# A statistics' row is stored from GpSimd's queue, behind its own low part, in place of SyncE's queue

## The chip, the core and the metric

The kernel runs on one core of a Trainium2 chip. The metric is device time in microseconds (us) of one execution; a time given for a kernel is the median of several runs. The profile belongs to one execution of its own. Engines are named as in the profile: PE (TensorE matmul), PEld (its weight load), DVE (VectorE), ACT (ScalarE), POOL (GpSimd), SP (SyncE). A "q" behind an engine's name (SPq, POOLq) marks what its queue does with DMAs.

## What is computed

64 clips of 10,240 samples go through an "audio tower", all in float32. Cut to what matters here:

```
h = relu(cnorm(conv(x, w0, stride 5)))     # 1 -> 128 channels, 2048 steps
h = relu(cnorm(conv(h, w1, stride 4)))     # 512 steps
h = relu(cnorm(conv(h, w2, stride 2)))     # 256 steps
h = relu(cnorm(conv(h, w3, stride 2)))     # 128 steps
f = h.T;  z = gelu(gelu(f @ m1 + b1) @ m2 + b2);  imp = sigmoid(z @ m3 + b3)
out = relu(cnorm(pool(imp, f)))            # 64 steps
out = out + attention(layernorm(out)); out = out + experts(layernorm(out))
```

`cnorm` subtracts the mean over the 128 channels at each time step and divides by their standard deviation. The reference's `conv` pads by reflection.

## The kernel before

The convolutions run in 19 rounds (`step(g, ...)`, g = 0 to 18). Round g does four clips of the second convolution (`conv1`, L1052, clips 4g to 4g+3) and, one and two rounds later, the same clips' third and fourth convolutions (`conv2` and `conv3`, L1077). The first convolution (`conv0`, L1034) of the next clip is laid in between `conv1`'s matmuls, one matmul at a time. Precision is kept by splitting each float32 operand into a high and a low part, so each product is three matmuls. The multilayer perceptron, pooling, attention and the experts follow from about 650 us on; the change does not touch them.

What `conv0` reads is prepared ahead, in four sets of 16 clips, one set for four rounds. The reciprocal standard deviation of `conv0`'s output follows from the input alone, so the kernel scales the input by it beforehand: 11 "statistics' rows" m for each set (10 taps and the bias), each 128 x 256. A row takes four steps: DVE scales it into `ps` (L798, 3 buffers), ACT writes its high part into `S` (L625, 4 slots), POOL its low part (the rest; `low`, L547), and a DMA stores both to `scratch` in device memory (`store`, L481). A whole set must be stored before the first of its clips is read back into `R` for `conv0` (`load`, L556 and L557, issued by POOL two clips ahead). ACT may reuse a slot of `S` only when the store of the row four before it has landed.

The first set is prepared before the rounds. The rows of the other three sets are made in the rounds just ahead, by the table `ROWS_AT`: in a round with g % 4 = 2, three rows at place 2 and two at place 4; in the round after it, three at place 0 and three at place 1. These are rounds 2 and 3, 6 and 7, 10 and 11. "Round 6" and "round 7" below stand for their kind, a "set" for such a pair, and a round without rows and without the variance's steps is called plain.

Every engine runs its own instructions in order and waits on semaphores. Three things share the queues around the change:

- POOL: behind each clip's share of rows comes `borders0` for the next clip: the read of `R` two clips ahead (L556, L557), then four one-column copies (L567) that fill the reflected borders of `A0`. `conv1` waits for these copies (`h0_pads`) at the 13th of its 24 matmuls, where the taps begin that reach over the border.
- SP: the stores of rows, the roots' stores (`roots<-rs`, L486) and the "wide" reads, which bring one row of inverse standard deviations to all 128 partitions (`RB<-roots`, L495). There are 7 wide reads for a round in 3 buffers, so the fourth waits for the first normalisation (`n_done`).
- The chain behind a wide read: DVE multiplies (`N`, L859), ACT scales and clips (`AF`, L673), DVE splits into high and low (`A`, L878 and L880), and `conv2` and `conv3` multiply.

```
for m, r in INNER_TAPS + BORDER_TAPS:
    if n < 12: pe.wait_ge(h0_low, clip * 4 + r + 1)
    elif n == 12: pe.wait_ge(h0_pads, clip * 4 + 4)
```

Of the kernel before, what the change touches and what calls it, by code (L numbers as in the profile page):

```python
# [6 lines left out]
F32 = mybir.dt.float32  # L7
# [7 lines left out]
P = 128  # L15
# [4 lines left out]
T0, T1, T2, T3 = 2048, 512, 256, 128  # L20
# [6 lines left out]
SET = P // CHUNKS  # L27
NSETS = B // SET
XW = STR0 * (CH - 1) + K0
NTAP = K0 + 1  # L30
# [65 lines left out]
def norms_before(g):  # L96
    return before(g, norm_tiles, 3)


def until(eng, sem, count):  # L100

    if isinstance(count, int) and count <= 0:
        return
    eng.wait_ge(sem, count)
# [294 lines left out]
def convolutions(nc, a, sb, s, bank):  # L399
# [11 lines left out]
    rstd_ready, scaled, high_ready, low_ready, rows_out = s.rstd_ready, s.scaled, s.high_ready, s.low_ready, s.rows_out  # L411
# [7 lines left out]
    scratch = nc.dram_tensor("scratch", (2 * NTAP, B * T0), F32, kind="Internal").ap()  # L419
# [21 lines left out]
    def row_slot(m):  # L441

        return S0[:, m % SR0] if m < NTAP else S[:, (m - NTAP) % SR]

    def row_out(m):
        return s.rows_out0[m % SR0] if m < NTAP else rows_out[(m - NTAP) % SR]

    def row_times(m):

        return m // SR0 if m < NTAP else (m - NTAP) // SR  # L450

    def rows_stored(eng, group):

        for m in range(NTAP * group, NTAP * (group + 1)):
            if m == NTAP * (group + 1) - 1 or row_out(m) not in [row_out(x) for x in range(m + 1, NTAP * (group + 1))]:
                eng.wait_ge(row_out(m), 16 * (row_times(m) + 1))

    def sync(sp):
        sp.dma_start(c0[:, :], a["c0"]).then_inc(c0_in, 16)

        x = a["xpad"]

        def load_x(group):
            if group:
                sp.wait_ge(scaled, NTAP * group)
            src = bass.AP(x.tensor, x.offset + group * SET * LPAD, [(LPAD, SET), (STR0 * CH, CHUNKS), (1, XW)])
            sp.dma_start(xs[:, :], src).then_inc(x_in, 16)

        load_x(0)

        tail = TAPROWS + 1
        for dst, src in ((w0[0:tail], a["w0"][0:tail]), (w0[tail:RROWS], a["w0"][TAPROWS:tail]),
                         (w0k[0:tail], a["w0k"][0:tail]), (w0k[tail:RROWS], a["w0k"][TAPROWS:tail])):
            sp.dma_start(dst, src).then_inc(const_in, 16)
        sp.dma_start(wraw[:, :, :], a["wconv"]).then_inc(w_in, 16)

        def store(m):
            group, k = divmod(m, NTAP)
            sp.wait_ge(low_ready, m + 1)
            rows = scratch[k:2 * NTAP:NTAP, group * SET * T0:(group + 1) * SET * T0]  # L480
            sp.dma_start(rows.rearrange("i (p t) -> p i t", p=P), row_slot(m).bitcast(F32)).then_inc(row_out(m), 16)  # L481

        def roots_stored(g):
            sp.wait_ge(rs_done, g)
            for turn in range(2):
                sp.dma_start(roots_of[turn * GS:(turn + 1) * GS, :], rs[turn:P:VROWS, :]).then_inc(roots_out, 16)  # L486

        def wide(g, n, tile):
            at = norms_before(g) + n
            group, turn = lane_of(tile)  # L490
            if n == 0:
                sp.wait_ge(roots_out, 32 * g)
            until(sp, n_done, at - NWIDE + 1)
            src = bass.AP(roots_of.tensor, roots_of.offset + (turn * GS + group) * T1, [(0, P), (1, T1)])
            sp.dma_start(RB[:, at % NWIDE, :], src).then_inc(wide_in[at % NWIDE], 16)  # L495

        for m in range(NTAP):
            store(m)
        rows_stored(sp, 0)
        sp.wait_ge(ones_out, 1)  # L500
        for clip in range(RSLOTS):
            for first, end, src in ((0, 2 * NTAP, 0), (2 * NTAP, TAPROWS, 0)):
                rows = scratch[src:src + end - first, clip * T0:(clip + 1) * T0]
                sp.dma_start(R[first:end, clip, :].bitcast(F32), rows).then_inc(s.r_first[clip], 16)
        load_x(1)

        def step(g, par):
            norms = list(enumerate(norm_tiles(g)))

            def rows(place):  # L510
                for m in rows_at(g, place):
                    store(m)

            def wides(first, end):
                for n, tile in norms[first:end]:
                    wide(g, n, tile)

            if g == NSETS * SET_GROUPS - SET_GROUPS:
                rows_stored(sp, NSETS - 1)
                for dst, name in ((raw1, "mlp1"), (raw2, "mlp2")):  # L520
                    sp.dma_start(dst, a[name]).then_inc(mlp_in, 16)
            rows(0)
            if has(g, "batch"):
                roots_stored(g)
            rows(1)
            wides(0, 3)
            rows(2)
            wides(3, 5)
            rows(3)
            wides(5, 7)  # L530
            rows(4)
            if g % SET_GROUPS == SET_GROUPS - 1 and set_at(g) + 1 < NSETS:
                load_x(set_at(g) + 1)

        each_iteration(sp, step)

    def gpsimd(pool):


        nc.gpsimd.memset(R[:, :, :].bitcast(F32), 1.0).then_inc(ones_out, 1)  # L540
        pool.wait_ge(ones_out, 1)

        def low(m):

            pool.wait_ge(high_ready, m + 1)
            at = row_slot(m)
            nc.gpsimd.tensor_tensor(at[:, 1, :], ps[:, m % 3, :], at[:, 0, :].bitcast(F32), ALU.subtract).then_inc(low_ready, 1)  # L547

        def load(clip):
            slot = clip % RSLOTS  # L550
            if clip % SET == 0:
                rows_stored(pool, clip // SET)
            if clip >= RSLOTS:
                pool.wait_ge(conv0_done, 4 * (clip - RSLOTS) + 4)
            src = scratch[:, clip * T0:(clip + 1) * T0]
            pool.dma_start(R[0:2 * NTAP, slot, :], src).then_inc(r_in[slot], 16)  # L556
            pool.dma_start(R[2 * NTAP:TAPROWS, slot, :], src[0:NTAP, :]).then_inc(r_in[slot], 16)  # L557

        def borders0(clip, slot):

            first = (clip + RSLOTS) % SET == 0
            if clip + RSLOTS < B and not first:
                load(clip + RSLOTS)
            waits_behind(pool, x_in, 16, (h0_low, clip * 4 + 4), (conv1_done, clip - 1))
            t = A0[:, slot]
            for (r, c), (r1, c1) in (((2, 0), (2, 1)), ((3, 0), (1, 1)), ((0, T1 + 1), (2, T1)), ((1, T1 + 1), (1, T1))):
                nc.gpsimd.tensor_copy(t[:, :, r, c:c + 1], t[:, :, r1, c1:c1 + 1].bitcast(F32))\  # L567
                    .then_inc(h0_pads, 1)
            if clip + RSLOTS < B and first:
                load(clip + RSLOTS)  # L570

        def borders(g, n, tile):
            level, s = tile
            if level == 3:
                return
            waits_behind(pool, x_in, 16, (al_done, splits_before(g) + n + 1))
            buf, w, c = (A1, T2, slice(s, s + 1)) if level == 1 else (A2, T3, slice(2 * s, 2 * s + 2))
            nc.gpsimd.tensor_copy(buf[:, :, 1, c, 0:1], buf[:, :, 1, c, 1:2].bitcast(F32)).then_inc(a_pads, 1)  # L578
            nc.gpsimd.tensor_copy(buf[:, :, 0, c, w + 1:w + 2], buf[:, :, 0, c, w:w + 1].bitcast(F32))\
                .then_inc(a_pads, 1)  # L580

        borders0(0, 0)

        def step(g, par):
            norms = tiles_of(g, norm_tiles, FULLN)
            for m in rows_at(g, 0):
                low(m)
            if has(g, "conv1"):
                for t in range(3):
                    borders0(g * 4 + (t + 1), (t + 1) % 2)  # L590
                    for m in rows_at(g, t + 1):
                        low(m)
            if has(g, "conv1") and not has(g, "next"):
                pool.wait_ge(mlp_in, 32)
                pool.wait_ge(conv0_done, B * 4)
                for k in range(KC):
                    nc.gpsimd.tensor_copy(W2[:, 0, k, :], raw2[:, k, :]).then_inc(s.w2_high, 1)
            for n in range(len(norms)):
                borders(g, n, norms[n])
            for m in rows_at(g, 4):  # L600
                low(m)
            if has(g, "next"):
                borders0(g * 4 + 4, 0)

        each_iteration(pool, step)
# [1426 lines left out]
def rows_at(g, place):  # L2032

    if set_at(g) >= NSETS:
        return []
    return [set_at(g) * NTAP + k for k in ROWS_AT.get((g % SET_GROUPS, place), ())]
# [6 lines left out]
def lane_of(tile):  # L2043

    return (tile[1], 0) if tile[0] == 1 else ({(3, 0): 0, (2, 0): 1, (2, 1): 2}[tile], 1)
# [83 lines left out]
```

## Time and profile before

| | |
|---|---|
| time, median of 3 runs (lowest to highest) | 1087.86 us (1086.12 to 1089.09) |
| profiled execution: its time, and its span | 1090.24 us, 1088.4 us |
| PE busy | 1024.2 us, 94% of the span |
| DVE, ACT, POOL busy | 733.9, 613.4, 325.8 us (67%, 56%, 30%) |
| rounds 6 and 7 (with rows) | 38.56 and 38.55 us each |
| a plain round (12) | 37.30 us |

The span is counted from the first to the last instruction, so the profiled execution's own time is a little longer. A round is read here from one variance matmul group (L1102) to the next. An engine's queueing DMAs is not in its busy share, except POOL's, which shows its DMA instructions as busy time.

### The profile page before, as it was taken

The page shows a single profiled execution, that of the slowest core. Times are in us where ns is not written, and L with a number is a line of the kernel's source. Part 1 is how long each engine was busy: PE and PEld are TensorE (multiplying, and loading weights), DVE is VectorE, ACT ScalarE, POOL GpSimd, SP SyncE. Part 2 cuts the span into 40 slices and gives each one's busy share as a digit, 9 for nine tenths or more (in the row PEclk, how much of TensorE's full clock was granted, in tenths as well). Part 3 has the DMA queues.
Part 4 walks back from the last instruction along what each step waited for, and adds up shares of the span by engine and source line. Part 5 has one row for each costly group of instructions (what it writes and reads, how often), then busy time and mean ns, then how long its engine had stood idle before and what let it go on. Part 6 is the DMA issues. An engine that isn't in the chain of part 4 may idle for free.

```text
span 1088.4 us, 16138 instructions
## 1 busy us (share of the span) xinstructions
PE 1024.2 (94%) x5100; PEld 795.9 (73%) x5100; DVE 733.9 (67%) x1652; ACT 613.4 (56%) x1159; POOL 325.8 (30%) x753
## 2 busy tenths in 40 slices
PE   6499999999999999999999998989999999899998
PEld 5378777777767877776777786657777777678887
DVE  6757777687786777777666777645334564699982
ACT  2345666566566566666656666644444343476765
POOL 1122244223343222333322230103000513387831
PEclk9699999999999999999999999999999999899998
DMA  2512245313435322434331321102000000122322
GB/s 67 170 31 70 63 134 148 80 43 99 106 91 152 89 55 75 127 107 147 96 82 54 85 79 50 50 13 101 2 1 1 1 2 1 55 62 67 85 75 54
DMA packets 62801, 78.09 MB, mean 72 GB/s; under 512 B 16393, under 2 KB 45100, under 8 KB 60220
## 3 DMA queue, kind: packets, MB, share of 16 engines
q1 hardware_dynamic: 57468, 60.20, 19.2%
q0 software_dynamic: 4960, 16.77, 6.2%
q8 instruction: 41, 0.67, 0.3%
q14 instruction: 44, 0.36, 0.1%
q10 hardware_dynamic: 288, 0.08, 0.0%
HBM read 54.51 MB, written 13.93 MB: 63 GB/s over the span
## 4 chain that ended last, share of the span: by engine, by line
PE 62%; DVE 17%; issue 6%; DMA 6%; ACT 5%; POOL 2%; SPq 1%; DVEq 0%; ACTq 0%; POOLq 0%
PE bank L1052 22%; PE bank L1457 18%; PE bank L1077 5%; DMA RB<-roots 4%; DVE N L859 3%; PE bank L1034 3%; DVE A L878 2%; PE bank L1102 2%; PE bank L1909 2%; DVE A L849 2%; DVE iv L957 2%; PE bank L1013 2%; PE bank L1470 1%; DVE ps L798 1%; DVE A L880 1%
## 5 line engine op out<-in xcount | busy, mean ns | idle before, releaser
L1052 PE MATMUL bank<-A,wc 128*128 128x512 f32 x1536 | 406.9, 399 | 1.9 <-DVE A L849 1.9
L1052 PEld LDWEIGHTS bank<-A,wc 128*128 128x128 f32 x1536 | 286.4, 189 | 78.5 <-issue 15.1
L849 DVE SCALAR_TENSOR_TENSOR A<-bank,A 128x512 fp32r<-128x512 f32 x256 | 171.1, 684 | 117.2 <-ACT A L641 115.1
L641 ACT ACTIVATE A<-bank 128x512 fp32r<-128x512 f32 x256 | 148.9, 598 | 93.1 <-PE bank L1034 89.9
L1457 PE MATMUL bank<-A,R 128*128 128x512 f32 x768 | 184.1, 395 | 4.7 <-ACT Y L1371 4.4
L1457 PEld LDWEIGHTS bank<-A,R 128*128 128x128 f32 x768 | 144.7, 189 | 40.3 <-ACT Y L1371 7.4
L1077 PE MATMUL bank<-A,wc 128*128 128x512 f32 x576 | 153.9, 402 | 15.1 <-DVE A L880 15.1
L1077 PEld LDWEIGHTS bank<-A,wc 128*128 128x128 f32 x576 | 105.8, 188 | 50.3 <-DVE A L880 26.4
L1034 PE MATMUL bank<-R,W 128*128 128x512 f32 x256 | 101.0, 399 | 20.9 <-DMA R<-scratch 20.9
L652 ACT ACTIVATE Y<-bank,bc 128x512 f32<-128x512 f32 x112 | 76.8, 686 | 73.7 <-PE bank L1052 49.3
L556 POOL DMA_DIRECT2D R<-scratch x62 | 33.1, 534 | 255.8 <-PE bank L1034 244.7
L1371 ACT ACTIVATE Y<-bank,cols 128x512 f32<-128x512 f32 x64 | 43.9, 688 | 110.6 <-PE bank L1457 110.6
L673 ACT ACTIVATE AF<-N,cols 128x512 f32<-128x512 f32 x96 | 79.2, 854 | 35.9 <-DVE N L859 35.5
L1415 DVE CAST A<-sq 128x512 fp32r<-128x512 f32 x64 | 31.6, 494 | 99.6 <-ACT sq L1371 99.5
L578 POOL CAST A<-A 128x2 fp32r<-128x2 f32 (+1 forms) x96 | 34.1, 355 | 178.3 <-DVE A L880 178.3
L859 DVE TENSOR_TENSOR N<-RB,Y 128x512 f32<-128x512 f32 x112 | 74.9, 686 | 17.1 <-DMA RB<-roots 17.0
L654 ACT ACTIVATE sq<-bank,bc 128x512 f32<-128x512 f32 x112 | 76.6, 684 | 0.0
L1034 PEld LDWEIGHTS bank<-R,W 128*128 128x128 f32 x256 | 48.9, 192 | 32.1 <-issue 20.9
L1586 POOL TENSOR_TENSOR sd<-sd,power 128x4 f32<-128x4 f32 (+1 forms) x48 | 45.6, 950 | 88.0 <-DVE sd L1700 88.0
L880 DVE TENSOR_TENSOR A<-AF,A 128x512 fp32r<-128x512 f32 x96 | 66.9, 697 | 3.3
L957 DVE RECIPROCAL iv<-vs 128x128 f32<-128x128 f32 x72 | 64.9, 929 | 0.6
L567 POOL CAST A<-A 128x2 fp32r<-128x2 f32 x256 | 47.1, 230 | 45.3 <-issue 37.9
(159 smaller groups left out, 1301.7 us busy)
## 6 DMA issues: line engine op xcount, KB each, us to landing
RB<-roots SPq DMA_DIRECT2D x112, 256.0 KB, 4.1
scratch<-S SPq DMA_DIRECT2D x44, 256.0 KB, 2.5
R<-scratch POOLq DMA_DIRECT2D x62, 176.0 KB, 3.4
GW<-wx SPq DMA_DIRECT2D x64, 129.0 KB, 2.2
R<-scratch POOLq DMA_DIRECT2D x62, 88.0 KB, 3.7
xs<-in_xpad SPq DMA_DIRECT2D x4, 642.5 KB, 6.2
wx<-in_wr SPq DMA_DIRECT2D x1, 2064.0 KB
out<-O SPq DMA_DIRECT2D x16, 128.0 KB, 2.0
```

Source lines behind the costliest of these rows:

```text
L641: nc.scalar.activation(A0[:, slot, 0, r, 1:T1 + 1], P0[r][:, :], ACT.Relu).then_inc(h0_high, 1)
L652: nc.scalar.activation(sums_of(par, tile), src[:, :], ACT.Identity, bias=bias)
L654: nc.scalar.activation(squares_of(par, tile), src[:, :], ACT.Square, bias=bias).then_inc(y_done, 1)
L673: nc.scalar.activation(dst, src, ACT.Relu, scale=cols[:, CG + level - 1:CG + level], bias=cols[:, CN + level - 1:CN + level]).then_inc(rel ...
L849: nc.vector.scalar_tensor_tensor(A0[:, slot, 1, r, 1:T1 + 1], P0[r][:, :], 0.0, A0[:, slot, 0, r, 1:T1 + 1].bitcast(F32), ALU.max, ALU.sub ...
L859: nc.vector.tensor_tensor(N[:, slot, :], RB[:, at % NWIDE, :], sums_of(1 - par, tile), ALU.mult)\
L880: nc.vector.tensor_tensor(lo, src, hi.bitcast(F32), ALU.subtract).then_inc(al_done, 1)
L957: nc.vector.reciprocal(iv[:, c], vs[:, c]).then_inc(iv_done, 1)
L1034: nc.tensor.matmul(P0[r][:, :], W0[:, :], R[:, slot, :].rearrange("p (e r q) -> p r e q", e=CHUNKS, r=4)[:, r], start=True, stop=True)\
L1052: mm = nc.tensor.matmul(conv_bank(g, s)[:, :], wc1[:, w, tap, :], A0[:, s % 2, x, r, o:o + T1], start=(n == 0), stop=(n == 23))
L1077: mm = nc.tensor.matmul(dst[:, :], wc23[:, wp, first + tap, :], buf[:, x, psi, cl, o:o + w], start=(n == 0), stop=(n == 11))
L1457: mm = nc.tensor.matmul(bank[z_bank(n)][:, :], lhs, rhs, start=(kc == 0 and at == 0), stop=(kc == depth - 1 and at == 2))
```

## The change

`store` takes the engine as an argument. For the first set, before the rounds, SP still stores. Inside the rounds POOL stores: each `low(m)` is followed by `store(pool, m)`, which waits until this low part is done and then issues the same DMA as before. SP's round keeps the roots' stores, the wide reads and the input's load.

```diff
+    def store(eng, m):
+        group, k = divmod(m, NTAP)
+        eng.wait_ge(low_ready, m + 1)
+        rows = scratch[k:2 * NTAP:NTAP, group * SET * T0:(group + 1) * SET * T0]
+        eng.dma_start(rows.rearrange("i (p t) -> p i t", p=P), row_slot(m).bitcast(F32)).then_inc(row_out(m), 16)
...
         for m in range(NTAP):
-            store(m)
+            store(sp, m)
...
-            rows(0)
             if has(g, "batch"):
                 roots_stored(g)
-            rows(1)
-            wides(0, 3)
-            rows(2)
-            wides(3, 5)
-            rows(3)
-            wides(5, 7)
-            rows(4)
+            wides(0, 7)
...
             norms = tiles_of(g, norm_tiles, FULLN)
-            for m in rows_at(g, 0):
-                low(m)
+            def rows(place):
+                for m in rows_at(g, place):
+                    low(m)
+                    store(pool, m)
+
+            rows(0)
             if has(g, "conv1"):
                 for t in range(3):
                     borders0(g * 4 + (t + 1), (t + 1) % 2)
-                    for m in rows_at(g, t + 1):
-                        low(m)
+                    rows(t + 1)
...
-            for m in rows_at(g, 4):
-                low(m)
+            rows(4)
```

On POOL, at the end of the first round with rows and the start of the one after it, the order before is this (L547 is the low part, L556 and L557 the read of `R`, L567 the border copies that `conv1` waits for):

```order
L547 TENSOR_TENSOR S<-ps,S 128x256 [waits high_ready] x2
L556 DMA R<-scratch 22x2048 [waits conv0_done]
L557 DMA R<-scratch 11x2048
L567 CAST A<-A 128x2 [waits conv1_done,h0_low,x_in]
L567 CAST A<-A 128x2 x3
L547 TENSOR_TENSOR S<-ps,S 128x256 [waits high_ready] x3
```

In the change, at the same place, with L536 for the low part, L462 for the store, L545 and L546 for the read and L556 for the border copies:

```order
L536 TENSOR_TENSOR S<-ps,S 128x256 [waits high_ready]
L462 DMA scratch<-S 128x2x256 [waits low_ready]
L536 TENSOR_TENSOR S<-ps,S 128x256 [waits high_ready]
L462 DMA scratch<-S 128x2x256 [waits low_ready]
L545 DMA R<-scratch 22x2048 [waits conv0_done]
L546 DMA R<-scratch 11x2048
L556 CAST A<-A 128x2 [waits conv1_done,h0_low,x_in]
L556 CAST A<-A 128x2 x3
L536 TENSOR_TENSOR S<-ps,S 128x256 [waits high_ready]
L462 DMA scratch<-S 128x2x256 [waits low_ready]
```

A store, with a wait for the low part just ahead of it, now stands behind each low part, and so ahead of the next read of `R` and the next border copies.

On SP, the same two rounds before (L481 the row's store, L486 the roots' stores, L495 the wide reads):

```order
L495 DMA RB<-roots 128x512 [waits n_done] x2
L481 DMA scratch<-S 128x2x256 [waits low_ready] x3
L495 DMA RB<-roots 128x512 [waits n_done] x3
L481 DMA scratch<-S 128x2x256 [waits low_ready] x5
L486 DMA roots<-rs 4x512 [waits rs_done]
L486 DMA roots<-rs 4x512
L481 DMA scratch<-S 128x2x256 [waits low_ready] x3
L495 DMA RB<-roots 128x512 [waits n_done,roots_out]
```

And in the change:

```order
L495 DMA RB<-roots 128x512 [waits n_done] x5
L486 DMA roots<-rs 4x512 [waits rs_done]
L486 DMA roots<-rs 4x512
L495 DMA RB<-roots 128x512 [waits n_done,roots_out]
L495 DMA RB<-roots 128x512 [waits n_done] x6
```

The eleven stores are gone from between the wide reads; nothing else on SP moved.

## Rows read from the trace of the kernel before

**Rows 1.** Page, part 1; waits (us, times, longest) of rounds 6-7, then 12-13.

```profile
PE 1024.2 (94%) x5100; PEld 795.9 (73%) x5100; DVE 733.9 (67%) x1652; ACT 613.4 (56%) x1159; POOL 325.8 (30%) x753
...
PE bank L1077 <- DVE A L880: 3.0, 4, 1.3
...
PE bank L1077 <- DVE A L880: 0.8, 2, 0.4
```

**Rows 2.** Busy time by stretch: rounds 6, 7 and plain round 12.

```profile
274.24:312.80 38.56, 36.79 (x163) 28.00 (x162) 30.02 (x49) 24.74 (x44) 11.45 (x34) 1.00 0.33 90
312.80:351.35 38.55, 37.33 (x168) 28.14 (x170) 28.60 (x46) 25.64 (x46) 17.23 (x50) 1.00 0.56 156
...
509.71:547.01 37.30, 36.90 (x166) 28.05 (x170) 25.30 (x41) 23.21 (x39) 10.93 (x36) 1.00 0.32 80
```

**Rows 3.** Timeline of PE, round 6 (start, us, instruction, idle before and releaser).

```profile
291.49 7.61 PE L1052 MATMUL bank<-A,wc 128*128 128x512 f32 x32
...
303.70 0.97 PE L1077 MATMUL bank<-A,wc 128*128 128x512 f32 x3 [1.31 <-DVE A L880]
```

**Rows 4.** Timeline of PE, round 7.

```profile
315.89 1.32 PE L1052 MATMUL bank<-A,wc 128*128 128x512 f32 x5
...
319.36 0.40 PE L1034 MATMUL bank<-R,W 128*128 128x512 f32 x1
...
322.40 1.33 PE L1052 MATMUL bank<-A,wc 128*128 128x512 f32 x5
...
328.94 1.32 PE L1052 MATMUL bank<-A,wc 128*128 128x512 f32 x5
...
341.93 0.96 PE L1077 MATMUL bank<-A,wc 128*128 128x512 f32 x3 [0.74 <-DVE A L880]
```

**Rows 5.** Timeline of POOL, round 6.

```profile
291.34 2.60 POOL L547 TENSOR_TENSOR S<-ps,S 128x256 fp32r<-128x256 f32 x3 [3.84 <-ACT S L625]
293.90 0.55 POOL L556 DMA_DIRECT2D R<-scratch  x1
...
294.93 0.94 POOL L567 CAST A<-A 128x2 fp32r<-128x2 f32 x4
```

**Rows 6.** Timeline of POOL, round 7.

```profile
314.84 0.55 POOL L567 CAST A<-A 128x2 fp32r<-128x2 f32 x4
315.35 2.12 POOL L547 TENSOR_TENSOR S<-ps,S 128x256 fp32r<-128x256 f32 x3
...
321.33 0.56 POOL L567 CAST A<-A 128x2 fp32r<-128x2 f32 x4 [2.55 <-issue]
323.92 2.37 POOL L547 TENSOR_TENSOR S<-ps,S 128x256 fp32r<-128x256 f32 x3 [2.03 <-ACT S L625]
```

**Rows 7.** POOL's DMAs (ns: min/median/max); a group that waits for its forerunner.

```profile
L556 POOL DMA_DIRECT2D R<-scratch x62: 525/525/739, 45.5 to 626.2; - x62
L557 POOL DMA_DIRECT2D R<-scratch x62: 497/497/525, 46.2 to 626.8; - x62
...
L1272 POOL TENSOR_SCALAR cs_less_n<-cs_less_n 128x520 f32<-128x520 f32 x16 | 12.4, 777 | 1.4
```

**Rows 8.** Timeline of SP, round 6, then round 7.

```profile
292.58 1.75 SPq L481 DMA_DIRECT2D scratch<-S  x3
294.88 6.38 SPq L495 DMA_DIRECT2D RB<-roots  x4
...
326.84 1.50 SPq L481 DMA_DIRECT2D scratch<-S  x3
```

**Rows 9.** Timeline of DVE, round 6, then round 7.

```profile
295.77 0.43 DVE L878 CAST A<-AF 128x512 fp32r<-128x512 f32 x1 [0.32 <-ACT AF L673]
...
300.22 0.69 DVE L859 TENSOR_TENSOR N<-RB,Y 128x512 f32<-128x512 f32 x1 [1.63 <-DMA RB<-roots]
...
338.45 0.69 DVE L859 TENSOR_TENSOR N<-RB,Y 128x512 f32<-128x512 f32 x1 [1.22 <-DMA RB<-roots]
```

**Rows 10.** POOL's smaller read, us to landing: the page's median; 292 to 303 us.

```profile
R<-scratch POOLq DMA_DIRECT2D x62, 88.0 KB, 3.7
...
R<-scratch POOLq DMA_DIRECT2D x1, 88.0 KB, 5.3
```

More of the change, by code:

```diff
@@ L475, in sync @@
         sp.dma_start(wraw[:, :, :], a["wconv"]).then_inc(w_in, 16)
[L477 to L481, printed above, removed]
         def roots_stored(g):
@@ L508, in step @@
             norms = list(enumerate(norm_tiles(g)))
-            def rows(place):
-                for m in rows_at(g, place):
-                    store(m)
             def wides(first, end):
```

## The prediction

> **What bounds the kernel now.** The busy shares come first: PE works 94% of the span and no other engine 70%, so a change counts only where it makes PE wait or ends a wait of PE [rows 1]. The table by stretch then shows where there is something to win or lose. Rounds 6 and 7, which make rows, take 38.56 and 38.55 us; the plain round takes 37.30. So the rows cost about 1.25 us a round, six times: 7.6 us in all, and that is the most that could be won [rows 2].
>
> PE's waits say what that is. In rounds 6 and 7 PE waits four times, 3.0 us, at `conv2` for DVE's split; in two plain rounds 0.8 us [rows 1]. The largest of the four are 1.31 us in round 6 and 0.74 in round 7, both ahead of `conv2`'s first half [rows 3, 4]. The remaining 0.95 stands ahead of its second halves; I give half to each round: 1.77 us of waiting in round 6, 1.21 in round 7. DVE in turn waited there for a wide read, 1.63 and 1.22 us [rows 9].
>
> Is SP's order to blame? In round 6 the three stores occupy SP from 292.58 to 294.33; the wide read behind them starts at 294.88, when the normalisation that it waits for is done [rows 8]. So the store's place in the queue does not hold it; only its bytes do, and those stay. In round 7 three stores, 1.50 us, stand right ahead of the wide reads, partly while the roots' stores land [rows 8].
>
> The last view is POOL beside PE, since every store is to go ahead of border copies for which `conv1` waits. In round 6 PE has 32 matmuls in a row from 291.49: 8 that end one clip and 24 of the next. They start 0.233 us apart ((7.61 less the last one's 0.39) / 31), so the 13th of the second clip, the 21st of the row, starts at 291.49 + 20 x 0.233 = 296.15 [rows 3]. POOL's border copies for it end at 294.93 + 0.94 = 295.87 [rows 5]. The slack is 0.28 us. In round 7 the corresponding matmul is the second of the five from 315.89, so 316.12 [rows 4], and the copies end at 315.39: slack 0.73 [rows 6]. The next two clips' need points are 322.63 and 329.17 by the same count [rows 4].
>
> **What a store costs POOL.** No row shows this store on POOL. Its nearest are POOL's reads of `R`: 525 ns with 22 rows, 497 with 11 [rows 7]. The store has 2 x 128 = 256 pieces of 1 KB. If pieces cost nothing, it takes as long as a read: d = 0.53 us, the lower end. If 11 more pieces add 28 ns each time, 2.55 ns a piece, it takes 0.497 + 245 x 0.00255 = 1.12 us; I take this, as it is what the two rows say about pieces. Twice that slope gives 1.75, my upper end (all 525 ns proportional to pieces would be 6.1 us, which the pair contradicts). Behind the low part there is also a wait for its end; POOL's instruction in the same position, which waits for its forerunner, idles 1.4 us in 16, 0.09 each [rows 7]. So each store adds 0.09 + d = 1.21 us ahead of what follows on POOL: the next low part, the read of `R`, the border copies, 33 times.
>
> The Trainium skill (DMA: Bandwidth & Descriptors, Latency and other measured facts) puts the first byte of a DMA from GpSimd at about 1 us, against 0.6 from SP, for the cores' work on descriptors. By an estimate that takes this 1 us as d, the sum below would be +4.7 us and the time 1092.5; no run here has yet shown such a store.
>
> **Round 6.** Low parts end where the read now begins, 293.90; three stores add 3.63, so the read starts at 297.53 [rows 5]. The read's two DMAs take 1.03 and the copies 0.56 (their time where nothing disturbs them [rows 6]): 299.12. PE needs them at 296.15, so it waits 2.97 us, where it did not wait before. This wait is not all lost: PE arrives later at `conv2`, whose split does not depend on it, and the old 1.77 us of waiting vanish. Net +1.20.
>
> **Round 7.** Two stores lie ahead of the next copies: 2 x 1.21 = 2.42 less the slack of 0.73 leaves PE waiting 1.69; both sides begin 1.20 later, which cancels. The copies end at 315.39 + 1.20 + 2.42 = 319.01. Then come three low parts, 2.12, with three stores, 3.63, a read, 1.03, and copies, 0.56 [rows 6]: 326.35. PE needs them at 322.63 + 1.20 + 1.69 = 325.52 and waits 0.83 more; before, the copies there idled 2.55 us for DVE, which was the cover. The third trio, 2.37 + 3.63 + 0.56, ends at 332.91, against a need at 329.17 + 3.72 = 332.89: just covered, and uncovered for any larger d. The 1.21 us of waiting at `conv2` vanish again. Net 1.69 + 0.83 - 1.21 = +1.31.
>
> **The sum.** A set costs 1.20 + 1.31 = 2.5 us, three sets 7.5 us. Removing 33 issues from SP counts nothing: SP has no compute, and its wide reads' landing matters only while PE waits for splits, which it then no longer does. Moved DMA bytes are the same. The profiled execution, 1090.24 us with a span of 1088.4, would become 1097.8; the median shown, 2.4 us lower, becomes 1095.4 us, +0.7%. Eight stores of a set stand ahead of a copy that is late, so each 0.1 us in d moves a set by 0.8 and the whole by 2.4 us; break-even is at d = 1.12 - 2.5/8 = 0.81.
>
> **Rivals.**
> *Cheap stores and earlier wide reads, so not slower.* With d = 0.53 the copies are late by 1.20 us in round 6 (3 x 0.62 less 0.28, less 0.38 as the copies move to a quieter spot) and by 0.51 in round 7, and in time for the second trio. Both are under the waits that they replace, 1.77 and 1.21. If the splits come when they came, the time stays 1087.9; if the wide reads land sooner, as no store precedes them in SP's queue, PE gains up to 0.57 + 0.70 a set, 3.8 us: 1084.1. For it speaks that DVE waits 1.63 and 1.22 us for wide reads [rows 9]; against it, that 256 pieces would have to cost what 22 do. It decides below d = 0.81.
> *`R` arrives late.* In round 7 the reads follow the stores on POOL's own queue. `conv0` of the clip after next starts at 319.36 [rows 4], 3.24 us after the need point, and the smaller read is issued 1.08 before the copies end, so it has 4.32 us to land. It takes 3.7 in the median but took 5.3 in the busy stretch of round 6 [rows 10]. At 5.3, PE waits 0.98 more, twice a set: +5.9, 1101.3.
> *DVE holds POOL's stores.* Beside DVE's work in round 6 the four border copies took 0.94 us, elsewhere 0.55 [rows 5, 6]; the stores would lie over two of DVE's casts, the first at 295.77, 0.43 us each [rows 9]. If a store stands still during each, a set pays 0.86 and the whole 2.6: 1098.0. The Trainium skill (SBUF — State Buffer, SBUF: two separate sides) states that mechanism: GpSimd writes a DMA's descriptors through a port pair that VectorE's faster copy modes lock, and its advice is to issue from SP or ACT; by that rule this rival holds, and the slower copies agree with it, while no row shows a held DMA.
> *A dear store*, d = 1.75: 0.63 above the value taken, on eight stores of a set, and the third trio is late too, 3 x 0.63: 6.9 a set, 20.8 in all, 1116.
>
> **How the numbers follow.** The forecast, 1095.4 with 1091 to 1100 (d from 0.95 to 1.3), gets 0.42; cheap stores 0.24, of which half gain; late `R` 0.15; DVE's hold 0.10; a dear store 0.09. Times within 0.3%, 3.3 us, can't be told from no change here. Faster is half of the cheap case, 0.12; same is its other half and a little of the forecast's lower edge, 0.15; slower is the rest, 0.73. The range leaves out the better half of the cheap case and most of the dear one: 1086 to 1108.
>
> **What would show it.** In the profile after, a POOL group `scratch<-S`, 33 times, at about 1.12 us a piece; new PE waits of `conv1` for POOL's `A` (the border copies) of about 3 us in round 6, 1.7 and 0.8 in round 7; the waits at `conv2` for DVE's split in those rounds nearly gone; rounds 6 and 7 of about 39.8 us, plain rounds unchanged at 37.3. The prediction is wrong if the store takes under 0.8 us, if the need points are later than counted (PE then shows no wait for the copies), or if PE shows waits for `R`.

## The result, and the profile after

The changed kernel takes 1112.31 us (median of 5 runs, 1110.76 to 1114.75), against 1087.86 for the kernel before in the same runs: a ratio of 1.0225, with a 95% interval from 1.0209 to 1.0242. The forecast was 1095.4 with a range to 1108. The sign of the loss was forecast and its place in part; its size was not: +24.5 us where +7.5 was worked out.

The page's first line after shows the same work on PE plus 6.5 us of busy time, and 33 more instructions on POOL, the stores [rows 1]:

```profile
PE 1030.7 (93%) x5100; PEld 800.1 (72%) x5100; DVE 736.0 (66%) x1652; ACT 615.5 (55%) x1159; POOL 357.4 (32%) x786
```

PE's waits, whole span (us in all, times, longest). In the changed kernel L1043 is `conv1`, L556 the border copies, L1068 `conv2`, L871 DVE's split:

```profile
PE bank L1043 <- POOL A L556: 26.6, 12, 4.3
PE bank L1025 <- DMA R<-scratch: 20.8, 1, 20.8
PE bank L1068 <- DVE A L871: 5.9, 11, 1.7
```

The first row is new: before, PE waited for no border copy in these rounds. The third was 15.1 us in 22 before. The second stands before the rounds and was there before (20.9).

Busy time by stretch: rounds 6 and 7, plain round 12, and within round 6 the wait and what follows it (the row's last columns are the granted clock, the DMA share and GB/s):

```profile
279.98:322.32 42.34, 38.28 (x164) 29.26 (x163) 31.33 (x49) 25.12 (x44) 14.76 (x37) 0.96 0.32 82
322.32:363.47 41.15, 37.24 (x163) 27.95 (x163) 28.16 (x46) 25.65 (x45) 23.88 (x58) 1.00 0.52 145
533.51:570.79 37.28, 36.88 (x166) 28.06 (x164) 25.30 (x41) 23.25 (x39) 10.97 (x36) 1.00 0.30 80
302.10:306.15 4.05, 0.00 (x0) 0.00 (x0) 3.67 (x7) 1.61 (x3) 3.75 (x9) 0.98 0.92 273
306.15:310.52 4.37, 4.37 (x12) 3.49 (x13) 3.35 (x6) 0.69 (x1) 2.33 (x8) 0.63 0.66 169
```

In the trace before, the variance groups that bound these rounds start at 274.17, 313.01 and 351.28, a little beside the bounds in [rows 2], so rounds 6 and 7 took 38.84 and 38.27 us there. Round 6 grew by 3.50 us and round 7 by 2.88, the plain round not at all. The last row holds something new: 12 matmuls take 4.37 us, at a granted clock of 0.63. That is a mean over both levels: 0.50 (1.2 GHz) from 306.15 to 309.00, then 1.00 (2.4 GHz) from 309.50 on. The stretch before it is the 4.05 us in which PE stood still.

The timeline of PE after shows all four places of a set, and the first and the last place of the third set (start, us, instruction, idle before and releaser):

```profile
306.15 4.53 PE L1043 MATMUL bank<-A,wc 128*128 128x512 f32 x12 [4.05 <-POOL A L556]
...
327.01 1.18 PE L1043 MATMUL bank<-A,wc 128*128 128x512 f32 x4 [1.44 <-POOL A L556]
...
334.60 1.20 PE L1043 MATMUL bank<-A,wc 128*128 128x512 f32 x4 [0.87 <-POOL A L556]
...
348.75 3.08 PE L1043 MATMUL bank<-A,wc 128*128 128x512 f32 x12 [1.59 <-POOL A L556]
...
470.51 5.49 PE L1043 MATMUL bank<-A,wc 128*128 128x512 f32 x12 [4.06 <-POOL A L556]
...
517.11 4.61 PE L1043 MATMUL bank<-A,wc 128*128 128x512 f32 x12 [4.27 <-POOL A L556]
```

Behind a wait of 1.59 us 12 matmuls take 3.08 us; behind 4.05, 4.06 and 4.27 they take 4.53, 5.49 and 4.61 (and 4.61 behind the 4.09 of the first set). Over the three sets round 6 waits 4.09, 4.05 and 4.06, and the last copies of round 7 make PE wait 1.60, 1.59 and 4.27.

POOL's timeline after shows why, first in round 6, then at the end of round 7's share (L536 low part, L462 store, L545 read of `R`, L556 border copies):

```profile
297.16 1.20 POOL L536 TENSOR_TENSOR S<-ps,S 128x256 fp32r<-128x256 f32 x1 [3.84 <-ACT S L616]
298.66 0.78 POOL L462 DMA_DIRECT2D scratch<-S  x1 [0.30 <-POOL S L536]
299.46 0.75 POOL L536 TENSOR_TENSOR S<-ps,S 128x256 fp32r<-128x256 f32 x1
...
302.79 0.73 POOL L462 DMA_DIRECT2D scratch<-S  x1 [0.30 <-POOL S L536]
303.52 0.55 POOL L545 DMA_DIRECT2D R<-scratch  x1
...
304.58 1.52 POOL L556 CAST A<-A 128x2 fp32r<-128x2 f32 x4
...
339.21 0.73 POOL L462 DMA_DIRECT2D scratch<-S  x1 [0.30 <-POOL S L536]
...
345.34 0.55 POOL L545 DMA_DIRECT2D R<-scratch  x1 [4.84 <-DMA scratch<-S]
...
347.44 1.26 POOL L556 CAST A<-A 128x2 fp32r<-128x2 f32 x4
```

Each store follows a wait of 0.30 us for its own low part and takes about 0.74. The four copies take 1.52 us here, 0.94 before [rows 5]. In round 7 the set's last store, issued at 339.21, holds up the read of `R` until 345.34: POOL's read waits for the whole set to have landed, and the last border copies stand behind that read. The DMA view of the stretch of that store (KB each, median us to landing):

```profile
scratch<-S POOLq DMA_DIRECT2D x1, 256.0 KB, 5.5
```

On SP the wide reads now begin before that store is issued. Before, the three last stores stood ahead of all wide reads [rows 8]:

```profile
338.46 11.74 SPq L495 DMA_DIRECT2D RB<-roots  x7
```

The loss adds up: PE's new waits 26.6 us; four groups of 12 matmuls behind the waits of 4 us and more, 4.61 + 4.53 + 5.49 + 4.61 less 4 x 3.08, 6.9 us; less the waits at `conv2` that vanished, 15.1 - 5.9 = 9.2. That is 24.3 of the 24.5 us between the spans (1112.9 and 1088.4); read by rounds, the six with rows take 24.9 us more and all the rest together 0.4 less, so 0.6 us of the rounds' growth is not in this sum.

### The profile page after: what moved, and what is told of

Its sections match the earlier page's. It is cut to its first block, busy times and chain, and to the rows that moved or that the text cites. A ratio compares the mean times of both kernels' runs of the same rounds, so it can differ in the third digit from the quotient of the medians.

```text
span 1112.9 us, 16138 instructions
## 1 busy us (share of the span) xinstructions
PE 1030.7 (93%) x5100; PEld 800.1 (72%) x5100; DVE 736.0 (66%) x1652; ACT 615.5 (55%) x1159; POOL 357.4 (32%) x786
## 4 chain that ended last, share of the span: by engine, by line
PE 67%; DVE 12%; POOL 8%; issue 6%; ACT 4%; DMA 3%; SPq 0%; DVEq 0%; ACTq 0%; POOLq 0%
PE bank L1043 24%; PE bank L1448 17%; PE bank L1068 8%; PE bank L1025 4%; PE bank L1093 3%; POOL S L536 2%; DVE N L850 2%; PE bank L1900 2%; POOL scratch L462 2%; DMA scratch<-S 2%; DVE A L869 2%; PE bank L1461 1%; PE bank L1004 1%; ACT AF L664 1%; POOL A L556 1%
## 5 line engine op out<-in xcount | busy, mean ns | idle before, releaser
L1043 PE MATMUL bank<-A,wc 128*128 128x512 f32 x1536 | 416.4, 405 | 28.5 <-POOL A L556 26.6
L1043 PEld LDWEIGHTS bank<-A,wc 128*128 128x128 f32 x1536 | 290.2, 192 | 110.6 <-POOL A L556 31.7
L1068 PE MATMUL bank<-A,wc 128*128 128x512 f32 x576 | 152.9, 404 | 5.9 <-DVE A L871 5.9
L1068 PEld LDWEIGHTS bank<-A,wc 128*128 128x128 f32 x576 | 108.1, 190 | 37.5 <-DVE A L871 11.6
L545 POOL DMA_DIRECT2D R<-scratch x62 | 33.2, 535 | 259.9 <-PE bank L1025 243.4
L567 POOL CAST A<-A 128x2 fp32r<-128x2 f32 (+1 forms) x96 | 31.7, 330 | 172.6 <-DVE A L871 172.3
L871 DVE TENSOR_TENSOR A<-AF,A 128x512 fp32r<-128x512 f32 x96 | 66.9, 697 | 3.3
L869 DVE CAST A<-AF 128x512 fp32r<-128x512 f32 x96 | 42.7, 444 | 39.1 <-ACT AF L664 39.1
```

What stands on the lines that cost most here:

```text
L869: nc.vector.tensor_copy(hi, src).then_inc(ah_done, 1)
L871: nc.vector.tensor_tensor(lo, src, hi.bitcast(F32), ALU.subtract).then_inc(al_done, 1)
L1043: mm = nc.tensor.matmul(conv_bank(g, s)[:, :], wc1[:, w, tap, :], A0[:, s % 2, x, r, o:o + T1], start=(n == 0), stop=(n == 23))
L1068: mm = nc.tensor.matmul(dst[:, :], wc23[:, wp, first + tap, :], buf[:, x, psi, cl, o:o + w], start=(n == 0), stop=(n == 11))
```

## Experiments

Each ratio is against the kernel before in the same series of runs: 1088.78 us for e1 to e4, 1089.65 for e5 to e8. Times of different series can be a microsecond or two apart for that reason alone.

**Stores behind the copies (e1).** The obvious cure, if POOL's order is all: the same stores by POOL, each group behind the next border copies.

```diff
                 for m in rows_at(g, place):
                     low(m)
-                    store(pool, m)
+                    waiting.append(m)
...
     (behind the four border copies)
+            flush()   # store(pool, m) for all that wait
```

> All 33 stores stay on GpSimd, but each group of them is issued behind the next border copies instead of ahead of them. Theory 1 (the loss is PE's wait for border copies that stand behind the stores): the PE waits for GpSimd's copies, 26.6 us in the changed kernel, go to under 2 us, and the time returns to 1084 to 1089 us. Rival (a store from GpSimd costs by itself, through its descriptor work beside VectorE or its transfers): the same number of stores with the same bytes, so at least 1105 us.

Measured: 1117.86 us, ratio 1.0268 (1.0235 to 1.0301), and in five of its six runs slower than the slowest of the change (1114.75). Busy time by stretch, rounds 6 and 7:

```profile
280.52:318.64 38.12, 37.15 (x164) 28.08 (x163) 30.11 (x49) 25.09 (x44) 13.17 (x37) 1.00 0.32 92
318.64:366.25 47.61, 39.86 (x163) 29.24 (x162) 28.53 (x46) 25.28 (x45) 22.36 (x58) 0.93 0.44 126
```

Round 6 is cured, even 0.72 under the kernel before (38.84). So there the stores' place ahead of the copies was all. Round 7 is worse. Timeline of POOL, then of PE, in it:

```profile
338.24 2.16 POOL L462 DMA_DIRECT2D scratch<-S  x3
345.76 0.55 POOL L545 DMA_DIRECT2D R<-scratch  x1 [5.36 <-DMA scratch<-S]
```

```profile
349.59 5.02 PE L1050 MATMUL bank<-A,wc 128*128 128x512 f32 x12 [4.90 <-POOL A L562]
```

The stores are cheap where they stand (0.72 us each, no wait ahead), but the last three are issued among the wide reads and land 5.4 us later (median); the read of `R` waits for them and takes the border copies with it. Besides, ACT waits up to 3.71 us for a slot of `S` to be stored, and PE waits 9.7 us in 15 at `conv1` for DVE (1.9 in 3 before); that the one leads to the other was not tried apart. My theory that POOL's time ahead of the copies explains the whole loss fell with this run.

**Round 6's three stores alone (e2).** POOL stores the three rows of round 6's place 2, SP the other eight at their old places.

```diff
+POOLED = ((2, 2),)
...
+                    if (g % SET_GROUPS, place) in POOLED:
+                        store(pool, m)
```

> GpSimd stores only the three rows of place 2 in rounds 2, 6 and 10; SyncE stores the other eight of a set where it did before. Theory 1: the round-6 term alone is left: a wait of 4.05 us, 12 matmuls behind it that take 1.6 us more than at full clock, less the 1.77 us at conv2 that it replaces: 3.8 to 3.9 us a set, so 1099.5 us. Rival (round 7's stores, the store's landing and the read behind it, make most of the loss): about 1090 us.

Measured: 1101.55, ratio 1.0112 (1.0074 to 1.0150). PE's waits, then its timeline in round 6:

```profile
PE bank L1065 <- POOL A L576: 12.2, 3, 4.1
```

```profile
304.17 5.49 PE L1065 MATMUL bank<-A,wc 128*128 128x512 f32 x12 [4.05 <-POOL A L576]
```

The three waits of round 6 come back as they were, and the slow matmuls behind them, with eight stores on SP. These are 12.2 of the 24.5 us, and they do not depend on POOL's stores in round 7.

**All but the last three (e3).** POOL stores eight rows of a set, SP the last three ahead of its wide reads.

```diff
-POOLED = ((2, 2),)
+POOLED = ((2, 2), (2, 4), (3, 0))
```

> GpSimd stores eight rows of a set, SyncE the last three (round 7, place 1), where it did before. Theory 1 with its third part (the last copies of round 7 wait behind a read that waits for the last store to land, 1.6, 1.6 and 4.3 us in the three sets, the last with 1.6 us of slow clock): those waits go, 9 us less than the changed kernel: 1103 us. Rival (the last copies are late only because GpSimd is late altogether): they stay late by over half, 1108 us or more.

Measured: 1105.45, ratio 1.0142 (1.0103 to 1.0182).

```profile
PE bank L1065 <- POOL A L576: 19.1, 9, 4.1
```

Against the change 7.5 us of waiting in 3 are gone, just those at the last copies (1.60 + 1.59 + 4.27 = 7.46). The nine that stay are round 6's and the first two of round 7. Not all of the 7.5 is the last store's: 2.5 of the 4.27 us are a pause of POOL that this run moves to another place (see the part on the third set's last copies).

**PE kept busy through the wait (e4).** The change, with the first 12 matmuls of the clip ahead of the copies done twice in rounds 2, 6 and 10: work is added, into the same bank, and the second pass starts it anew.

```diff
+            if s == 3 and g in (2, 6, 10):
+                (the 12 matmuls of INNER_TAPS, once more)
```

> The changed kernel, with the first 12 matmuls of the fourth clip's conv1 in rounds 2, 6 and 10 done twice (the second time from the start, so the result is the same): 2.8 us of more TensorE work that lies inside the 4.05 us wait for the copies. Theory 2 (the 12 matmuls behind this wait take 4.4 us in place of 2.8 because TensorE's granted clock fell after its idle time): the clock stays up, 1.6 us less three times: 1107.5 us. Rival (those matmuls are slow from what the DMAs or VectorE do beside them): no change, 1112.3 us, and the 12 matmuls still take over 4 us.

Measured: 1106.91, ratio 1.0168 (1.0134 to 1.0201): 36 matmuls more, and 5.4 us less than the change. Timeline of PE in round 6, then busy time by stretch behind this wait and behind the third set's last one, where nothing was filled in:

```profile
303.71 3.07 PE L1051 MATMUL bank<-A,wc 128*128 128x512 f32 x12 [1.30 <-POOL A L556]
```

```profile
303.71:306.60 2.89, 2.88 (x12) 2.37 (x13) 2.72 (x5) 0.68 (x1) 2.02 (x6) 1.00 0.83 226
511.15:515.50 4.35, 4.35 (x10) 3.46 (x11) 1.54 (x3) 0.00 (x0) 2.08 (x8) 0.50 0.96 332
```

With the wait filled the granted clock stays at 1.00, and the 12 matmuls take 3.07 us. In the change these three groups took 4.61 + 4.53 + 5.49 - 3 x 3.08 = 5.4 us more, about what the run gives back: 5.4 us between the medians, 6.3 when each is set against the kernel before in its own series. So that part of the loss is the clock after PE stood still, not the copies.

**SP's order alone (e5).** The kernel before, no store on POOL; in round 7 SP issues three wide reads ahead of the set's last three stores, and in round 6 five in place of three ahead of the first three.

```diff
-            rows(1)
             wides(0, 3)
-            rows(2)
+            rows(1)
             wides(3, 5)
+            rows(2)
```

> The kernel before with SyncE's order changed alone: the stores of place 1 go behind the first three wide reads, those of place 2 behind the fifth. GpSimd issues no store. Theory 3 (the third part of the loss is that the set's last store lands late beside or behind wide reads, and the next set's first read of R and the last copies of round 7 stand behind it): it appears here without any store on GpSimd: PE waits for the border copies at 183, 342 and 500 us, 2 us or more each, and the kernel is slower than before by 5 us or more, over 1093 us. Rival (late landing comes from GpSimd's queue): no such wait, and the wide reads that come 1.5 us sooner make it no slower than before, 1084 to 1088 us.

Measured: 1104.43, ratio 1.0143 (1.0114 to 1.0172). Timeline of SP, of POOL and of PE in round 7, and the landing of the three stores:

```profile
328.83 1.28 SPq L495 DMA_DIRECT2D RB<-roots  x3
330.16 1.55 SPq L481 DMA_DIRECT2D scratch<-S  x3
```

```profile
336.94 0.55 POOL L556 DMA_DIRECT2D R<-scratch  x1 [7.85 <-DMA scratch<-S]
```

```profile
340.85 5.42 PE L1052 MATMUL bank<-A,wc 128*128 128x512 f32 x12 [4.85 <-POOL A L567]
```

```profile
scratch<-S SPq DMA_DIRECT2D x3, 256.0 KB, 5.0
```

POOL issues nothing new here and the kernel still loses 15 us. With three reads of 256 KB ahead of them the stores land in 5.0 us (2.5 before, in the same stretch, from the trace); the read of `R` waits 7.85 and PE 4.85. These waits have two parts, since the stores are also issued later than before, 2.5 us behind the roots' stores (327.64 to 330.16) and not at once [rows 8]: the reads ahead of them wait for the roots to land. The late landing thus belongs to the traffic ahead of the store, not to POOL's queue.

**Wide reads held back (e8).** The reverse: the change, and SP waits in rounds 3, 7 and 11 until the set's stores have landed.

```diff
+            if g in (3, 7, 11):
+                rows_stored(sp, set_at(g))
             wides(0, 7)
```

> The changed kernel; in rounds 3, 7 and 11 SyncE waits for the set's stores to land before it starts the round's wide reads. Theory 3 (the last store lands 5.5 us after its issue because it shares the DMA engines with the wide reads): it lands in 3 us or less, GpSimd's read of R starts 2 us or more sooner, and the last copies' wait (1.6, 1.6, 4.3 us) goes, at the price of later wide reads and waits at conv2; the time is not worth predicting closer than 1107 to 1114 us. Rival (a store from GpSimd's queue lands late by itself): it still takes over 5 us.

Measured: 1115.12, ratio 1.0234 (1.0206 to 1.0263). Timeline of POOL, the landing of the last store, and PE's waits at `conv2`:

```profile
342.51 0.73 POOL L462 DMA_DIRECT2D scratch<-S  x1 [0.30 <-POOL S L538]
...
345.70 0.55 POOL L547 DMA_DIRECT2D R<-scratch  x1 [1.91 <-DMA scratch<-S]
```

```profile
scratch<-S POOLq DMA_DIRECT2D x1, 256.0 KB, 2.6
```

```profile
PE bank L1070 <- DVE A L873: 14.0, 19, 2.2
```

The store from POOL lands in 2.6 us when no wide read is under way, and the wait at the last copies goes, but for 0.51 us in the third set, where POOL's pause (below) comes back. The wide reads then come late, and PE waits at `conv2` instead (14.0 us against 5.9). The mechanism is confirmed from both sides; the time came out 1 us above the range that I had expected, as the waits at `conv2` took back what the last copies gave.

**Each store one low part later (e6).** The change, with `store(m-1)` behind `low(m)`: each store has another operation between it and its own low part.

```diff
-                    store(pool, m)
+                    if i:
+                        store(pool, some[i - 1])
+                if some:
+                    store(pool, some[-1])
```

> The changed kernel, but GpSimd issues a row's store behind the next row's low part, so that only the last store of a group waits for a low part just ahead of it. Of the store's price of 0.74 + 0.30 us ahead of the copies the 0.30 goes for two of three. Theory 1 (copies late by the sum of what stands ahead of them): round 6's wait falls from 4.05 to about 3.45 us, round 7's first two from 2.3 to 1.4 in sum: 1.5 us a set, 4.5 in all, 1107.8 us. Rival (the wait is covered by something else, such as VectorE holding the port): no change, 1112.3 us.

Measured: 1099.82, ratio 1.0100 (1.0070 to 1.0129), 8 us under what I expected. Timeline of PE, round 6, and the last copies of the third set:

```profile
300.60 3.08 PE L1047 MATMUL bank<-A,wc 128*128 128x512 f32 x12 [2.86 <-POOL A L556]
...
503.18 4.48 PE L1047 MATMUL bank<-A,wc 128*128 128x512 f32 x12 [3.55 <-POOL A L556]
```

The wait of 0.30 us is gone for all 33 stores, not for two of three: between a group's last low part and its store stands the store before it. 1.2 us less waiting in round 6 takes the 12 matmuls back to 3.08 us; only the wait of 3.55 still slows them. So the saving counts twice, which my expectation had not allowed for. Later waits shrink too, to 0.71 at the first place of round 7 and none at the second.

**Round 6's stores behind the copies, the rest on SP (e7).** What the runs point to as harmless: only the part that e1 cured.

```diff
 POOLED = ((2, 2),)
...
-                        store(pool, m)
+                        waiting.append(m)
```

> GpSimd stores only the three rows of place 2 in rounds 2, 6 and 10, behind the border copies; SyncE stores the other eight where it did before. In the run that put all stores behind the copies round 6 took 38.12 us against 38.56 before. Theory 1 and 3: no copies and no read of R are late, so no loss is left, and 0.44 us a set may be won: 1086.5 us, at most the time before. Rival (any store on GpSimd costs): 1092 us or more.

Measured: 1087.58 (12 runs, 1084.52 to 1092.21), ratio 0.9986 (0.9966 to 1.0005): no difference from the kernel before that can be told. Timeline of POOL in round 6, then PE's waits, where no row for POOL's copies is left:

```profile
293.01 0.94 POOL L582 CAST A<-A 128x2 fp32r<-128x2 f32 x4
293.90 2.31 POOL L470 DMA_DIRECT2D scratch<-S  x3
```

```profile
PE bank L1097 <- DVE A L900: 14.2, 21, 1.9
```

Behind the copies three stores cost POOL 0.77 us each and PE nothing. Taking them off SP gains nothing either: the waits at `conv2` stay (15.1 before). The 0.72 us by which e1's round 6 was shorter shows here as 0.22 (38.62 us against 38.84), and not in the time.

## Why the prediction missed

**The price of a store: close.** Forecast 1.12 + 0.09 = 1.21 us. Measured: issue 0.740 in the median, at most 0.803, and 9.8 us of waiting in 33, 0.30 each; 1.04 together. The group and the wait:

```profile
L462 POOL DMA_DIRECT2D scratch<-S x33: 725/740/803, 134.1 to 504.9; - x33
...
POOL scratch L462 <- POOL S L536: 9.8, 33, 0.3
```

The pieces cost less than the two reads' slope said ((740 - 497) / 245 = 1.0 ns each, not 2.55), the wait more. The issue alone is under the break-even of 0.81; with its wait, 1.04 against 0.81 + 0.09 = 0.90, it is not, so the rival of cheap stores did not hold. The prediction had named a store of under 0.8 us as a sign that it was wrong; that sign came, and yet the loss was larger than forecast, for the reasons below.

**Round 6: the mechanism right, two terms mis-sized.** Forecast 2.97 us, measured 4.05 to 4.09. The step "the copies 0.56 (their time where nothing disturbs them)" failed: they took 1.52, +0.96. The low parts, 2.56 in a row before, took 1.20 + 0.75 + 1.23 = 3.18 apart, +0.62. The three stores with their waits took 3.18 in place of 3.63, -0.45. Sum 4.10. The copies lay beside two of DVE's multiplications of `N`:

```profile
304.53 1.28 DVE L850 TENSOR_TENSOR N<-RB,Y 128x512 f32<-128x512 f32 x2
```

The Trainium skill (SBUF — State Buffer, SBUF: two separate sides) describes an exclusive lock on a port pair for such a pair: a DVE operation with two inputs in SBUF and a GpSimd operation that reads it. The slow copies agree with it; that the lock is their cause is argued from the rows alone, as no run took DVE's work away. The rival "DVE holds POOL's stores" itself did not happen: no issue took over 0.803 us, also beside DVE.

**Round 7, first two places: right, the second by luck.** 1.69 and 0.83 forecast, 1.44 and 0.87 measured. At the second place two errors cancel: three stores with their waits took 3.18 us for the 3.63 forecast, the copies 1.14 for 0.56. The waits at `conv2` went as forecast: 9.2 us, against 3 x (1.77 + 1.21) = 8.9.

**Round 7, last copies: the step that failed most.** The prediction ended at the third trio, "just covered", and said of the stores taken from SP's queue that this "counts nothing" and that "Moved DMA bytes are the same". The third trio's copies were indeed in time; the next copies, at the end of the round, were left out. The bytes are the same, but they now lie behind wide reads that used to lie behind them. The last store lands in 5.5 us, the read of `R` waits 4.84, PE 1.6 to 4.3 us in each set: 7.5 us where I had none. The store itself is not late: it is issued 3.1 us ahead of PE's row of `conv1` (339.21 and 342.35), before 2.5 us (327.8 and 330.33). e3 removes the wait, e5 makes one without POOL, e8 undoes it by holding the reads back. That POOL's read waits for the last store stood in the trace before, 9.6 us in 3, longest 3.2 (POOL, then PE, round 7):

```profile
331.44 0.55 POOL L556 DMA_DIRECT2D R<-scratch  x1 [3.21 <-DMA scratch<-S]
...
333.48 1.03 POOL L567 CAST A<-A 128x2 fp32r<-128x2 f32 x4
```

```profile
330.33 7.59 PE L1052 MATMUL bank<-A,wc 128*128 128x512 f32 x32
```

There it was hidden, with the copies done at 333.48 + 1.03 = 334.51 and PE's need at 330.33 + 20 x 0.2325 = 334.98. A margin of 0.47 us, unread. The Trainium skill (DMA: Bandwidth & Descriptors, Issuing engines are not separate DMA queues) says that DMAs of all issuing engines share the same 16 DMA engines and interleave; the pair e5 and e8, 5.0 and 2.6 us for the same 256 KB, agrees. The rival "`R` arrives late" looked at the read's landing, for which PE never waited in the rounds; it was the copies behind the read that were late.

**The third set's last copies: a pause of POOL.** There PE waits 4.27 us, in the other sets 1.6, in the same code. POOL's timeline after has the difference, ahead of the second of the read's two DMAs:

```profile
515.31 0.50 POOL L546 DMA_DIRECT2D R<-scratch  x1 [2.54 <-issue]
```

The row names nothing that POOL waited for. Counted from the start of the execution, this is POOL's 129th DMA. All eight kernels here in which POOL issues more than 128 show such a pause, and each ahead of the 129th: 2.5 to 2.6 us at this place in the change, e1, e4 and e8, 2.3 in e6; 2.8 us at 562 in e3; 1.7 us in e2 and e7 at 616 and 604, where the rows put it down to a matmul of PE and no PE wait for POOL's copies follows. The kernel before and e5 issue 124 from POOL and show none. So 33 more DMAs brought a pause that the kernel before never reached. It is 2.5 of the 4.27 us, and the slow matmuls behind that wait (4.61 in place of 3.08) come with it. What POOL does in the pause stays open.

**The granted clock: a term left out.** The prediction costed a wait at its own length. Four waits of 4.05 to 4.27 us cost 6.9 more in the matmuls behind them; e4 shows it for three of the four.

Forecast and measured then differ, over three sets, by +3.3 (round 6's waits, 12.2 for 8.9), -0.6 (round 7's first two places, 6.9 for 7.6), +7.5 (last copies, of which 2.5 are the pause), +6.9 (clock) and -0.3 (`conv2`): 16.8 us, on top of 7.5, makes 24.3 of 24.5. The dear store would have given 1116, nearly the time measured, with a wrong cause: its store of 1.75 us was measured at 0.74.

Two slips in the prediction's working change nothing in its sum: six times 1.25 us is 7.5 and not 7.6, and the rows cost 1.54 us in round 6 and 0.97 in round 7, not 1.25 in each, which is 2.5 together either way.

## What to carry to other kernels

When a DMA is moved from one queue to another, ask not only what it delays on its new engine but which transfers it used to precede, and who waits for its landing: here the place ahead of the wide reads was worth 2.5 against 5.5 us. Follow each moved step to its last reader, and read the margin there before calling it covered. A PE wait of some 4 us cost more than its length here, because the matmuls behind it ran at a lower granted clock; work that fills the wait, even useless work, was cheaper than the wait.

## What the hardware showed that was not expected

- POOL's DMA that waits for POOL's own operation just before it starts 0.30 us after that ends, all 33 times; with another operation between them (e6) the row shows no wait.
- POOL's 129th DMA of an execution started 1.7 to 2.8 us late in all eight kernels that issue so many, whatever stood around it.
- The clock does not follow the length of a wait alone: 12 matmuls took 3.08 us behind 2.86 us of standing still (e6), 4.48 behind 3.55 (e6), 4.53 behind 4.05, but in e7 4.38 behind 1.92. That last one has no second case in these runs:

```profile
464.28 4.38 PE L1097 MATMUL bank<-A,wc 128*128 128x512 f32 x12 [1.92 <-DVE A L900]
```
